# Spreading the keys over TensorE's row groups in a decoder layer: from eight picking products to one product and 28 transfers per attention

**Profiler page.** One profiled execution on the slowest core, in us unless ns is written; L12 is line 12 of the kernel. 1 busy time (PEld: TensorE's weight loads), 2 busy tenths in 40 slices (PEclk: granted clock), 3 DMA queues, 4 the chain that ended last, 5 costly groups with the idle time before them and its releaser, 6 DMA issues.

```text
span 249.2 us, 6130 instructions; the slowest of 8 cores (248.5 to 249.2 us)
## 1 busy us (share of the span) xinstructions
PE 233.9 (94%) x2597; PEld 195.4 (78%) x2597; DVE 144.0 (58%) x291; ACT 113.5 (46%) x180; POOL 150.8 (61%) x82
## 2 busy tenths in 40 slices
PE   1979999999999989999999999999999999989994
PEld 1969988888889767678999887778876767868783
DVE  3635655568676772373734466675675237999332
ACT  2284532544766544505259536777665752010000
POOL 5099673157699733005269999888997995050500
PEclk9999999999999999999999999999999999999999
DMA  6999809851122200019960459122216020000022
GB/s 143 294 330 337 292 4 249 266 187 46 45 87 84 87 4 3 0 40 272 330 203 3 137 193 281 70 84 88 84 20 239 7 80 0 3 0 0 0 87 84
DMA packets 9119, 29.66 MB, mean 119 GB/s; under 512 B 1146, under 2 KB 1540, under 8 KB 9092
## 3 DMA queue, kind: packets, MB, share of 16 engines
q1 hardware_dynamic: 8496, 28.22, 36.4%
q10 hardware_dynamic: 596, 1.05, 1.1%
HBM read 28.22 MB, written 1.05 MB: 117 GB/s over the span
## 4 chain that ended last, share of the span: by engine, by line
PE 78%; DVE 11%; DMA 4%; issue 2%; ACT 2%; POOL 1%; SPq 1%; DVEq 0%
PE acc L846 14%; PE acc L847 12%; PE acc L848 12%; PE acc L1022 11%; PE heads L962 6%; PE heads L1007 6%; DMA w_raw<-in_chunks 4%; PE heads L848 3%; PE heads L846 3%; PE heads L847 3%; DVE mx L773 3%; PE heads L936 1%; PE heads L997 1%; PE acc L976 1%; PE heads L967 1%
## 5 line engine op out<-in xcount | busy, mean ns | idle before, releaser
L363 POOL TENSOR_TENSOR w_lo<-w_raw,w_hi 128x1024 fp32r<-128x1024 f32 x43 | 102.1, 2397 | 61.9 <-ACT w_hi L503 55.0
L503 ACT ACTIVATE w_hi<-w_raw 128x1024 fp32r<-128x1024 f32 x43 | 44.5, 1058 | 5.9 <-POOL w_raw L453 2.7
L846 PE MATMUL acc<-ht_hi,w_hi 128*128 128x256 f32 x144 | 43.3, 301 | 1.6 <-DVE ht_lo L661 1.6
L773 DVE TENSOR_REDUCE mx<-heads 128x4 fp32r<-128x1024 f32 (+1 forms) x32 | 33.5, 1088 | 15.7 <-PE heads L962 9.2
L847 PE MATMUL acc<-ht_hi,w_lo 128*128 128x256 f32 x144 | 40.6, 282 | 0.0
L848 PE MATMUL acc<-ht_lo,w_hi 128*128 128x256 f32 x144 | 40.6, 282 | 0.0
L846 PEld LDWEIGHTS acc<-ht_hi,w_hi 128*128 128x128 f32 x144 | 27.4, 190 | 6.1 <-issue 5.0
L847 PEld LDWEIGHTS acc<-ht_hi,w_lo 128*128 128x128 f32 x144 | 27.5, 191 | 0.2
L848 PEld LDWEIGHTS acc<-ht_lo,w_hi 128*128 128x128 f32 x144 | 27.5, 191 | 0.0
L543 ACT ACTIVATE probs_a<-heads 128x1024 f32<-128x1024 f32 (+1 forms) x16 | 13.8, 915 | 17.9 <-PE heads L1013 13.0
L543 ACT ACTIVATE probs_b<-heads 128x1024 f32<-128x1024 f32 (+1 forms) x16 | 13.8, 916 | 11.1 <-PE heads L1013 7.6
(11 more groups left out here) (213 smaller groups left out, 487.0 us busy)
## 6 DMA issues: line engine op xcount, KB each, us to landing
w_raw<-in_chunks SPq DMA_DIRECT2D x43, 512.0 KB, 6.1
xres<-in_x SPq DMA_DIRECT2D x4, 256.0 KB, 4.7
c_raw_lo<-in_ctx SPq DMA_DIRECT2D x2, 512.0 KB, 8.9
out_x<-xres ACTq DMA_DIRECT2D x4, 256.0 KB, 2.4
bo_sb<-in_bo SPq DMA_DIRECT2D x1, 512.0 KB, 7.7
c_raw_hi<-in_chunks SPq DMA_DIRECT2D x1, 512.0 KB, 7.7
c_raw_lo<-in_chunks SPq DMA_DIRECT2D x1, 512.0 KB, 8.5
h_raw_hi<-in_chunks SPq DMA_DIRECT2D x1, 512.0 KB, 6.6
```

Of the source, the lines that this page charges most:

```text
L363: tensor_tensor(lo, raw_place(c), hi.bitcast(FP32), ALU.subtract).then_inc(lo_split[PLACE[c]], 1)
L503: return nc.scalar.activation(dst, src, ACT.Copy)
L773: nc.vector.reduce_max(mx[n % 2][:, qt, :].rearrange("p (g d) -> p g d", d=HD)[:, :, 0], by_block_of_heads[:, :, qt, 0:nk], AX.X).then_inc ...
L846: high = nc.tensor.matmul(dst, left[0], right[0], start=first, stop=False)
```

**Starting point.**

| | us |
|---|---|
| median of 3 runs | 266.74 |
| lowest and highest of them | 251.41, 266.86 |
| profiled execution, device time | 251.03 |
| its span on the slowest core (cores 248.5 to 249.2) | 249.2 |
| PE busy | 233.9 (94%) |
| POOL busy | 150.8 (61%) |
| DVE busy | 144.0 (58%) |
| ACT busy | 113.5 (46%) |
| mean over the span, all DMA queues | 119 GB/s |

**Task.**

```python
# x: (8, 256, 1024), ctx: (8, 256, 1024); 32 query heads, 8 key/value heads of 32
x = x + attn(_layernorm(x), Wq, Wk, Wv, Wo)             # rotary q and k, causal softmax
x = x + xattn(_layernorm(x), ctx, ctx, Wq, bq, Wk, bk, Wv, bv, Wo, bo)   # no mask
x = x + ffn_fp8(_layernorm(x), weight, weight_scale)    # blocks of 128, one 1024x1024 product
# in both attentions four query heads share one key head:
k = (x @ Wk).reshape(b, s, 8, 32).transpose(0, 2, 1, 3)
qg = q.reshape(b, 8, 4, s, 32)
scores = einsum('bkgqd,bkmd->bkgqm', qg, k) / sqrt(32)
```

**Modification.** Only the first key head of each attention is still spread by a picking product, copied by ScalarE. The keys of the other seven are written into `keys` by transfers from SBUF to SBUF, four for each head (one for each group of 32 rows, 64 KB each), 28 in each attention. SyncE issues them behind the loads of the chunks O.1 (heads 1 and 2), O.2 (heads 3 and 4) and O.3 (heads 5 to 7). The maxima of a unit wait for its own head's four transfers. VectorE no longer copies keys.

```diff
-KEYS_AT = [{6: "K0.0", 10: "K0.1"}, {0: "K1.0", 3: "K1.1"}]
+KEYS_AT = [{6: "K0.0"}, {0: "K1.0"}]
+KEYS_AFTER = {"O0.1": (0, range(1, 3)), "O0.2": (0, range(3, 5)), "O0.3": (0, range(5, 8)),
+              "O1.1": (1, range(1, 3)), "O1.2": (1, range(3, 5)), "O1.3": (1, range(5, 8))}
...
+        def wait_keys(engine, attn, u):
+
+            engine.wait_ge(keys_in[u], 16 * G * (attn + 1))
...
         def part_free(engine, t):
 
             if t >= PARTS:
                 name = TILE_NAMES[t - PARTS]
+                attn, i = int(name[1]), int(name[3:])
                 if name[0] == "K":
-                    wait_full(engine, f"{name} {G - 1}")
+                    if i == 0:
+                        wait_full(engine, f"{name} 0")
+                    for u in range(max(G * i, 1), G * i + G):
+                        wait_keys(engine, attn, u)
...
+            def keys_to_row_groups(attn, heads):
+
+                for u in heads:
+                    t = TILE[f"K{attn}.{u // G}"]
+                    sp.wait_ge(hi_ready, t + 1)
+                    sp.wait_ge(lo_ready, t + 1)
+                    at_least(sp, score_full, unit_of(attn, 0))
+                    head = slice(HD * (u % G), HD * (u % G + 1))
+                    for g in range(G):
+                        sp.dma_start(keys[HD * g:HD * (g + 1), u, :, :].bitcast(FP32), part[t % PARTS][head, :, :].bitcast(FP32))\
+                          .then_inc(keys_in[u], 16)
...
                     sp.dma_start(raw_place(n), chunks[n]).then_inc(raw_in[PLACE[n]], 16)
                     loaded[0] += 1
+                    if CHUNK_NAMES[n] in KEYS_AFTER:
+                        keys_to_row_groups(*KEYS_AFTER[CHUNK_NAMES[n]])
...
-                        copy_keys(act, scalar_copy, KEYS_AT[attn][sl - 1], keys_act, (0, 1))
+                        copy_keys(act, scalar_copy, KEYS_AT[attn][sl - 1])
...
-                    if sl - 1 in KEYS_AT[attn]:
-                        copy_keys(dve, nc.vector.tensor_copy, KEYS_AT[attn][sl - 1], keys_dve, (2, 3))
...
-                for g in range(G):
-                    use = f"{name} {g}"
-                    nc.tensor.matmul(take_bank(use).rearrange("p (w t) -> p w t", t=T),
-                                     pick[:, g, :, :].rearrange("p c d -> p (c d)"),
-                                     part[t % PARTS][:, :, :], start=True, stop=True).then_inc(acc_full[BANK[use]], 1)
+                nc.tensor.matmul(take_bank(use).rearrange("p (w t) -> p w t", t=T), pick[:, :, :].rearrange("p c d -> p (c d)"),
+                                 part[t % PARTS][:, :, :], start=True, stop=True).then_inc(acc_full[BANK[use]], 1)
...
                 if u == 0:
-
-                    pe.wait_ge(keys_act, (attn + 1) * K_CHUNKS)
-                    pe.wait_ge(keys_dve, (attn + 1) * K_CHUNKS)
+                    pe.wait_ge(first_keys, attn + 1)
+                else:
+                    wait_keys(pe, attn, u)
```

More of the change, by code:

```diff
@@ L83 @@
             + [("rows", 4), ("K0.0", 4), ("K0.1", 5), ("V0.0", 6), ("V0.1", 7)]
-            + [(f"K0.{i} {g}", g) for i in range(K_CHUNKS) for g in range(G)]
+            + [("K0.0 0", 0)]
             + [(f"Q0.{u}", 4 + u % 2) for u in range(UNITS)]
@@ L87 @@
             + [("h0", 4), ("h1", 5), ("K1.0", 2), ("K1.1", 3), ("V1.0", 6), ("V1.1", 7), ("h2", 0), ("h3", 1)]
-            + [(f"K1.{i} {g}", g) for i in range(K_CHUNKS) for g in range(G)]
+            + [("K1.0 0", 0)]
             + [(f"Q1.{u}", 4 + u % 2) for u in range(UNITS)]
@@ L200, in decoder_layer @@
         ident = sb("ident", [P, P], FP32)
-        pick = sb("pick", [P, G, G, HD], FP32R)
+        pick = sb("pick", [P, G, HD], FP32R)
         ones_r = sb("ones_r", [P, P], FP32R)
@@ L280, in decoder_layer @@
         lo_ready = sem("lo_ready")
-        keys_act = sem("keys_act")
-        keys_dve = sem("keys_dve")
+        first_keys = sem("first_keys")
+        keys_in = [sem(f"keys_in{u}") for u in range(NKV)]
         max_full = sem("max_full")
@@ L318, in part_free, with copy_keys @@
                 name = TILE_NAMES[t - PARTS]
+                attn, i = int(name[1]), int(name[3:])
                 if name[0] == "K":
-                    wait_full(engine, f"{name} {G - 1}")
-                else:
[L322 to L333, removed]
+                    if i == 0:
+                        wait_full(engine, f"{name} 0")
+                    for u in range(max(G * i, 1), G * i + G):
+                        wait_keys(engine, attn, u)
+                else:
+                    engine.wait_ge(score_full, unit_of(attn, i) + 1)
+        def copy_keys(engine, copy, name):
+            at_least(engine, score_full, unit_of(int(name[1]), 0))
+            wait_full(engine, f"{name} 0")
+            copied = copy(keys[:, 0, :, :], bank(f"{name} 0").rearrange("p (w t) -> p w t", t=T))
+            copied.then_inc(acc_out[BANK[f"{name} 0"]], 1)
+            wait_drained(engine, f"{name} 0")
+            engine.sem_inc(first_keys, 1)
         def kt_view(t, cols):
@@ L431, in _ @@
             step(nc.gpsimd.memset(ones[:, :], 1.0))
-            step(nc.gpsimd.tensor_copy(pick[:, :, :, :], ident[:, :].rearrange("p (g d) -> p g d", d=HD).unsqueeze(2)
-                                       .to_broadcast([P, G, G, HD])))
+            step(nc.gpsimd.tensor_copy(pick[:, :, :], ident[:, 0:HD].unsqueeze(1).to_broadcast([P, G, HD])))
             step(nc.gpsimd.memset(ones_r[:, :].bitcast(FP32), 1.0))
@@ L929, in copied_keys @@
             def copied_keys(name):
-                t = TILE[name]
+                t, use = TILE[name], f"{name} 0"
                 pe.wait_ge(hi_ready, t + 1)
                 pe.wait_ge(lo_ready, t + 1)
-                for g in range(G):
-                    use = f"{name} {g}"
-                    nc.tensor.matmul(take_bank(use).rearrange("p (w t) -> p w t", t=T),
-                                     pick[:, g, :, :].rearrange("p c d -> p (c d)"),
-                                     part[t % PARTS][:, :, :], start=True, stop=True).then_inc(acc_full[BANK[use]], 1)
+                nc.tensor.matmul(take_bank(use).rearrange("p (w t) -> p w t", t=T), pick[:, :, :].rearrange("p c d -> p (c d)"),
+                                 part[t % PARTS][:, :, :], start=True, stop=True).then_inc(acc_full[BANK[use]], 1)
             def maxima(attn, u):
```

**Forecast.** The prediction took TensorE to bound both attentions, with 78% of the span in the chain of waits. From 251.0 us it took 3.1 for dropped picks and added 1.5 for head 1's wait: 249.4 us, within 247.0 and 253.0.

**Outcome.** Change in run time: +3.7%.

| | before | after |
|---|---|---|
| profiled execution, us | 251.03 | 259.36 |
| span of the slowest core | 249.2 | 257.4 |
| spans of the cores | 248.5 to 249.2 | 251.8 to 257.4 |
| PE busy | 233.9 | 233.0 |
| DVE busy / ACT busy | 144.0 / 113.5 | 138.9 / 110.5 |

The changed kernel takes 1.037 times as long (95% interval 1.030 to 1.044). The ratio compares executions in which no die ran at a lowered clock; the plain medians (270.28 us after) hold others too. 249.4 us had been forecast, within 247.0 and 253.0.

A forecast was written before the change was run, and what follows sets the result against it.

The forecast's parts named there:

- What the picks cost: TensorE, both attentions: one pick in two of four groups left, other two groups removed; 3.1 us saved, all on the path.
- Where head 1's keys land: Second attention, behind the load of O1.1: keys estimated at 143.9 us, a TensorE wait of 1.5 us delaying all behind it.
- Heads 2 to 7 have a whole unit each, about 7 us, and land in time.: Later heads' key transfers: each has about 7 us to land before its unit, so no wait was added.
- the rival: SyncE over 1 us per transfer: head 1 4 us late, heads 2, 3 late, loads slip; about 257 us; slower chance 0.09.

**Why the prediction was wrong.**

The change replaces products by 28 transfers per attention, each issued by SyncE, which also issues the weights' loads in a fixed order. The main cause of the slowdown is that issuing costs SyncE 0.58 us for each transfer, 18.9 us for the 28 of the second attention, at the one place where two things stand behind them: the release of the key tiles and the weights' loads. A new query tile takes the place of a key tile, and ScalarE, which writes it, waits in its program order until the transfers out of the key tile have landed; its exponentials wait with it. TensorE then idles up to 4.4 us at once and comes back at half clock. With the same 28 transfers issued about 11 us earlier, all behind the load of the second attention's chunk O.0, the median core was 2.2 us faster than before instead of 4.9 slower, and the ratio of times fell from 1.037 to 0.998.

- **What the picks cost: right.** The forecast took 3.1 us out of TensorE for the 14 of 16 picks that were dropped. A group of four had cost 0.93 us; with one left, the neighbouring products stand 0.35 us apart instead of 1.05. Over the eight cores the first attention's first unit began 1.6 us earlier on average (31.1 instead of 32.7 us; 0.3 of it because TensorE's first product, which waits for GpSimd's set-up, came at 5.1 instead of 5.4), and the way from its last unit to the second attention's first took 46.1 us on every core instead of 47.6 to 47.7: 3.2 us together.
- **Where head 1's keys land: right in kind, near in size.** It said that TensorE would wait 1.5 us for the keys of head 1, the first that a transfer brings, in the second attention. It waited 1.0 us on the slowest core and 0.2 to 1.4 on the others.
- **The step that failed: "Heads 2 to 7 have a whole unit each, about 7 us, and land in time."** The heads were in time for the products that read them. But a key tile gives its place to a query tile, and it is free only when its last transfer has landed. Query tiles 2 and 3 waited for that: ScalarE idled 7.6 and 5.4 us in front of them on the slowest core, against 3.2 and 0.5 before, and wrote them 3.6 and 6.2 us later. The forecast asked who reads what the transfers write, and not who overwrites what they read. With places for five such tiles instead of four those waits vanished and the ratio fell to 1.019.
- **The price of issuing was only in the rival.** The forecast's sentence against itself (heads 1 to 3 late and the loads slipping behind, about 257 us) named the right engine, but made it hang on more than a microsecond for each transfer. At 0.58 us SyncE already ran without a pause for 20 us. Its own account did not come true either: head 1 was 1.0 us late and not 4, heads 2 and 3 were not what TensorE waited for, and the slipped loads cost ScalarE 0.7 us on the slowest core; they bite only once a fifth tile takes the other wait away (5.8 us). So 257 us lies near the measured 259.4 by luck. The trace of before had a hint: SyncE's loads there took 0.33 us each at the median and up to 1.3. The Trainium skill, "DMA: Bandwidth & Descriptors", section "Issuing engines are not separate DMA queues", calls the sequencer's time to initiate a DMA "usually small relative to the DMA itself". Here it was 0.58 us beside 2.7 us to landing for one transfer, but with 28 issued in a row the last was issued 19.8 us after the first began, and that set when the tiles came free. With 14 transfers of double size in each attention, at 0.57 us each, the ratio was 1.014 (a kernel that leaves out the right keys and keeps the bytes).
- **The clock was left out.** Behind 4.3 us of idle TensorE the granted clock was 0.50 from 162 to 166 us and 0.71 from 166 to 170, and that unit took 10.4 us instead of 7.6: 2.8 of the 8.9 us that units 0 to 4 lost. The Trainium skill, "TensorE: Matmul & The Clock Gate", Part 1, says that half rate is the clock's resting state and activity releases it; the trace agrees, with 0.50 behind the idle stretch and full clock again on the busy TensorE of the later units.
- **The gain that stayed small.** With the second attention's transfers issued early the stalls were gone, and even so the time did not fall clearly below before's (0.998, interval 0.994 to 1.002), though the median core gained 2.2 us of the forecast 3.1. About 0.1 us a unit goes back in the second attention, 0.8 us in all: in every kernel that has its transfers there, TensorE idles about 0.28 us in front of the maxima of an undisturbed unit instead of about 0.16. The added wait for the head's semaphore is the only new thing on TensorE at that place, but it was not tried apart, and in the first attention the same wait cost nothing (8.0 us a unit with it and without). The rest is spread: in that kernel the slowest core lies 2.1 us above the median one, 0.6 before. In two further executions of it single cores reached 250.4 and 254.1 us; with these two the mean time is 1.002 times that of before. The spread has more than one source. In its profiled execution the slowest core had lost its 2 us at 17 us, before the first transfer of keys was issued: TensorE waited 2.6 us for the layer norm's result, 1.1 to 1.8 on the other cores, and the granted clock behind it was 0.57 from 18 to 22 us. Another source is 0.3 to 2.5 us of idle TensorE in the first attention: in the profiled executions it befell 11 of 40 cores in the five kernels with transfers there, and none of 24 in the three without. What TensorE waits for there the profile does not name, and it stays open. Without any transfers a core can stand out too, but rarely: in 3 of 34 executions of before one core was 1.8 to 2.2 us above the median one.

**What to carry to other kernels.**

Before work is moved from an engine into many small transfers, multiply their number by the issuing price that the trace shows for that queue, and lay that block of time over everything that stands behind it in the same queue. Check both ends of a transfer: who waits for what it writes, and who waits for its source to come free, above all an engine with something urgent behind that wait. If the block has to be paid, put it where the queue has slack; if it can be cut, fewer and larger transfers cost the queue less, but each lands later.

**What the runs showed of the hardware.**

- A transfer from SBUF to SBUF took SyncE 0.51 us at least and 0.58 us at the median for 32 rows and 64 KB, and 0.46 and 0.57 us for 64 rows and 128 KB. A load of 512 KB took 0.33 us after a pause and 0.56 right behind a transfer. Landing took 2.4 to 2.9 us for 64 KB (the medians of the changed kernel's cores), 2.0 to 2.5 us in the kernel that issued the second attention's early, and 4.7 to 5.4 us for 128 KB.
- With transfers in the first attention single cores stall: in the changed kernel core 7 idled 2.5 us in front of these products, core 3 1.4 us, core 6 0.3 us, and the other five had none of it. The timeline of core 7 after (the products of the values and of the sums):

```profile
66.83 0.86 PE L1038 MATMUL acc<-probs_a,ones 128*32 128x256 f32 x16 [2.45 <-issue]
```

The granted clock of core 7 stayed full behind it (1.00 from 64 to 72 us). In the kernel with 14 transfers of 128 KB in each attention a gap of the same 2.45 us on core 4 was followed by half clock (0.50 from 60 to 64 us), and that unit took 14.0 us instead of 8.0. A time that is the slowest of eight cores collects such events, so a gain on the median core can be invisible in it.
